# Key and query projections of the next block between the last transposes of an MLP, one wait per weight, and W1 and W2 in swapped places

### What is the reference?

```python
for i in range(NUM_BLOCKS):                      # 4 blocks, 4 heads of 128
    y = _cond_layer_norm(x, cond, s1_w[i], s1_b[i], b1_w[i], b1_b[i])
    y = _sparse_attention(y, src, dst, wq[i], bq[i], wk[i], bk[i], wv[i], bv[i], wo[i], bo[i])
    x = x + y
    y = _cond_layer_norm(x, cond, s2_w[i], s2_b[i], b2_w[i], b2_b[i])
    y = jax.nn.relu(y @ m_w1[i] + m_b1[i]) @ m_w2[i] + m_b2[i]
    x = x + y
...
q = (x @ wq + bq).reshape(N, H, Dh) * Dh ** (-0.5)
k = (x @ wk + bk).reshape(N, H, Dh)
```

### What was edited?

W2 takes the second place of the weight buffer and W1 the third. Each weight gets a semaphore, and its user waits for it alone; the output projection also waits for the attention output pair by pair. VectorE splits the next head's weights one tile earlier, after the last W1 matmul. TensorE runs the six pieces of the next block's key and query projections between and behind the last two transposes of E, in the order key 0, key 1, (last transpose), query 0, query 1, key 2, query 2. The signal for key and the one for the first query piece are now given together, after key 2. The projections ahead of the first block stand before the loop and keep their order.

```diff
-        Wo, W1, W2 = (w3[:, j] for j in range(3))
+        Wo, W2, W1 = (w3[:, j] for j in range(3))
...
-                for j, w in enumerate(("wo", "m_w1", "m_w2")):
-                    if j == 1:
-                        sp.wait_ge(s["qk"], NT * NH * i + NT * NH)
+                def block_weight(j, w, s_):
                     sp.dma_start(w3[:, j], A["L0_gnn_" + w][ds(i, 1)].rearrange("o (k p) d -> p (o k) d", p=P)
-                                 ).then_inc(s["mlpw_in"], 16)
-                sp.dma_start(stack[0:KK], stack_dram[:, ds(6 * i + 2, 6), :]).then_inc(s["mlpw_in"], 16)
+                                 ).then_inc(s_, 16)
+                block_weight(0, "wo", s["wo_in"])
+                sp.dma_start(stack[0:KK], stack_dram[:, ds(6 * i + 2, 6), :]).then_inc(s["wo_in"], 16)
                 sp.dma_start(b1c[:, :], A["L0_gnn_m_b1"][ds(i, 1)].rearrange("o (k p) -> p (o k)", p=P)
-                             ).then_inc(s["mlpw_in"], 16)
+                             ).then_inc(s["w1_in"], 16)
+                sp.wait_ge(s["qk"], NT * NH * i + NT * NH)
+                block_weight(2, "m_w1", s["w1_in"])
+                block_weight(1, "m_w2", s["w2_in"])
...
-                act.wait_ge(s["mlpw_in"], 80 * i + 96)
...
+                        if q == 0:
+                            act.wait_ge(s["w1_in"], 32 * i + 32)
...
+            def kq_piece(n, b):
+
+                m, dst = ((1, ps_s), (0, ps_t))[n]
+                return project(dst[:, 512 * b:512 * b + YCHUNKS[b][1] * TR], m, b)
...
+            pe.wait_ge(s["y_low"], NT)
+            for n in range(2):
+                kq_proj(0, n)
...
-                pe.wait_ge(s["y_low"], NT * (i + 1))
-                for n in range(2):
-                    kq_proj(i * NH, n)
...
-                pe.wait_ge(s["mlpw_in"], 80 * i + 96)
-                pe.wait_ge(s["ot_ready"], NP * NH * i + NP * NH)
+                pe.wait_ge(s["wo_in"], 32 * i + 48)
...
                         t = st["A"]
+                        if t % 2 == 0:
+                            pe.wait_ge(s["ot_ready"], NP * NH * i + NP * (NH - 1) + t // 2 + 1)
...
                         pe.wait_ge(s["lnT_ready"], nb + LNQ["A", 2 * q + 1] + 1)
+                        if q == 0:
+                            pe.wait_ge(s["w1_in"], 32 * i + 32)
...
                         t = st["D"]
+                        if t == 0:
+                            pe.wait_ge(s["w2_in"], 16 * i + 16)
...
+                        if st.get("E") == NT - 2:
+                            pe.wait_ge(s["w_split"], 2 * NH * (i + 1) + 1)
+                            pe.wait_ge(s["y_low"], NT * (i + 1) + YCHUNKS[1][0] + YCHUNKS[1][1])
+                            kq_piece(0, 0)
+                            pe.wait_ge(s["x_added"], NLN * (i + 1))
+                            kq_piece(0, 1)
+                        if st.get("E") == NT - 1:
+                            kq_piece(1, 0)
+                            pe.wait_ge(s["y_low"], NT * (i + 1) + NT - 1)
+                            kq_piece(1, 1)
+                            pe.wait_ge(s["y_low"], NT * (i + 1) + NT)
+                            kq_piece(0, 2).then_inc(s["proj"], 2)
+                            kq_piece(1, 2).then_inc(s["proj"], 1)
...
-                                if t == NT - 3:
+                                if t == NT - 4:
+                                    dve.wait_ge(s["w1_ps"], NP * (i + 1))
                                     split_qk(i * NH + NH)
                                     split_v(i * NH + NH)
```

More of the change, by code:

```diff
@@ L273, in graph_kernel @@
         wqk_in wv_in x_out0 x_out1 x_out2 x_out3 y_low w_hi w_split proj proj_ev proj_lo vproj vT_ready v_t v_ready qk scored negmax exped probs_t pt_ready pv r_ps r_ready rden_ready
-        ot_ready mlpw_in stats std y_ready cond_ps ln_t lnT_ready wo_ps x_added w1_ps h_ready
+        ot_ready wo_in w1_in w2_in stats std y_ready cond_ps ln_t lnT_ready wo_ps x_added w1_ps h_ready
         x0_in0 x0_in1 x0_in2 x0_in3 fin_x fin_std x1_ready x1_out base_in rg_tab rg_idx rg_in0 rg_in1 rg_in2 rg_in3 rg_in4 rg_nd rg_oh rg_coef rg_ps rg_acc yt_zero
@@ L394, in _ @@
             sp.wait_ge(s["wstack_out"], 16 * len(WEIGHT_PART) * (NB + 1))
-            sp.dma_start(stack[0:KK, 4:6, :], stack_dram[:, 0:2, :]).then_inc(s["mlpw_in"], 16)
+            sp.dma_start(stack[0:KK, 4:6, :], stack_dram[:, 0:2, :]).then_inc(s["wo_in"], 16)
             def head_weights(g, i, h):
@@ L814, in _ @@
             pe.wait_ge(s["condS_in"], 16 * len(COND_PART))
-            pe.wait_ge(s["mlpw_in"], 16)
+            pe.wait_ge(s["wo_in"], 16)
             def first_transposed(n):
@@ L827, in _, with project, kq_proj @@
             first_transposed(NT - 1)
-            with pe.Fori(0, NB) as i:
[L830 to L850, removed]
+            def project(o_, m, b):
+                t0, tn = YCHUNKS[b]
+                for k in range(KC):
+                    hi = yT_hi[:, k, t0 * TR:(t0 + tn) * TR]
+                    lo = yT_lo[:, t0 // 2:(t0 + tn) // 2, k, :]
+                    mm(o_, w_hi[:, m, k, :], hi, k == 0, False)
+                    mm(o_, w_hi[:, m, k, :], lo, False, False)
+                    last = mm(o_, w_lo[:, m, k, :], hi, False, k == KC - 1)
+                return last
+            def kq_piece(n, b):
+                m, dst = ((1, ps_s), (0, ps_t))[n]
+                return project(dst[:, 512 * b:512 * b + YCHUNKS[b][1] * TR], m, b)
+            def kq_proj(g, n):
+                if n == 0:
+                    pe.wait_ge(s["w_split"], 2 * g + 1)
+                for b in range(len(YCHUNKS)):
+                    last = kq_piece(n, b)
+                    if n == 1 and b == 0:
+                        last.then_inc(s["proj"], 1)
+                last.then_inc(s["proj"], 1)
+            pe.wait_ge(s["y_low"], NT)
+            for n in range(2):
+                kq_proj(0, n)
+            with pe.Fori(0, NB) as i:
                 def v_transposes(g, b):
@@ L1228, in around_blocks @@
                 dve.wait_ge(s["x1_ready"], t + 1)
-            dve.wait_ge(s["mlpw_in"], 16)
+            dve.wait_ge(s["wo_in"], 16)
             split_qk(0)
```

### What did one profiled run look like?

One profiled execution on the slowest core, in us unless ns is written; L12 is line 12 of the kernel. 1 busy time (PEld: TensorE's weight loads), 2 busy tenths in 40 slices (PEclk: granted clock), 3 DMA queues, 4 the chain that ended last, 5 costly groups with the idle time before them and its releaser, 6 DMA issues. The chain is left out here.

```text
span 2582.8 us, 37856 instructions
## 1 busy us (share of the span) xinstructions
PE 2331.5 (90%) x12852; PEld 1795.8 (70%) x12853; DVE 1229.2 (48%) x2584; ACT 738.4 (29%) x1025; POOL 427.9 (17%) x494
## 2 busy tenths in 40 slices
PE   1777499999989999998999999899999959999998
PEld 0667388887558888655888865588886546666664
DVE  7878843334554333454443346434334544445442
ACT  0121144443115444311444431244442120010000
POOL 5555551000000000000000000000000035444440
PEclk9988699999999999999999999999999989999999
DMA  1211010003000000300000030000015144444441
GB/s 23 86 28 32 3 15 13 12 3 108 16 26 13 12 12 15 96 21 22 13 12 12 22 89 21 22 13 12 12 42 171 42 132 134 122 114 132 117 127 41
DMA packets 84557, 126.72 MB, mean 49 GB/s; under 512 B 20233, under 2 KB 45867, under 8 KB 84249
## 3 DMA queue, kind: packets, MB, share of 16 engines
q1 hardware_dynamic: 63033, 71.78, 9.4%
q0 software_dynamic: 21376, 53.14, 7.9%
HBM read 109.10 MB, written 18.08 MB: 49 GB/s over the span
## 5 line engine op out<-in xcount | busy, mean ns | idle before, releaser
L748 PE MATMUL ps<-hbuf 128*125 128x125 bf16 (+2 forms) x5200 | 714.4, 293 | 73.6 <-DVE hbuf L1146 32.6
L748 PEld LDWEIGHTS ps<-hbuf 128*125 128x125 bf16 (+2 forms) x5200 | 632.8, 177 | 185.9 <-issue 82.6
L1271 DVE CUSTOM_DVE_ANT_0 hbuf<-ps,arena 125x1250 f32<-125x1250 f32 x160 | 233.5, 1459 | 335.2 <-PE ps L748 335.2
L652 ACT ACTIVATE hbuf<-hbuf,small 125x1250 f32<-125x1250 f32 x160 | 214.2, 1339 | 340.6 <-DVE small L1276 340.6
L556 POOL CAST idx<-ed 128x5 int32 x40 | 8.1, 203 | 1714.6 <-DMA x_dram<-xs 1701.5
L562 POOL DMA_INDIRECT hbuf<-x_dram,idx x200 | 193.3, 967 | 218.1 <-PE ps L748 180.6
L748 PE MATMUL ps<-y_hi,w_hi 128*128 128x500 f32 (+1 forms) x576 | 213.5, 371 | 13.3 <-DVE y_lo L1200 11.1
L664 ACT ACTIVATE hbuf<-ps 125x1250 f32<-125x1250 f32 x160 | 194.7, 1217 | 45.3 <-PE ps L910 44.4
L748 PE MATMUL ps<-y_lo,w_hi 128*128 128x500 f32 (+1 forms) x576 | 205.7, 357 | 0.0
L748 PE MATMUL ps<-y_hi,w_lo 128*128 128x500 f32 (+1 forms) x576 | 205.7, 357 | 0.0
L910 PEld LDWEIGHTS ps<-ident,hbuf 125*125 125x125 f32 x1600 | 196.9, 188 | 6.7
(11 more groups left out here) (180 smaller groups left out, 2735.5 us busy)
## 6 DMA issues: line engine op xcount, KB each, us to landing
xs<-x_dram SPq DMA_DIRECT2D x4, 2500.0 KB
x_dram<-xs SPq DMA_DIRECT2D x40, 250.0 KB
w<-in_L_gnn_m_w SPq DMA_DIRECT2D x8, 1024.0 KB
arena<-in_L_gnn_bases SPq DMA_DIRECT2D x8, 1024.0 KB, 13.8
hbuf<-in_L_gnn_wq SPq DMA_DIRECT2D x16, 256.0 KB
hbuf<-in_L_gnn_wk SPq DMA_DIRECT2D x16, 256.0 KB
hbuf<-in_L_gnn_wv SPq DMA_DIRECT2D x16, 256.0 KB
w<-in_L_gnn_wo SPq DMA_DIRECT2D x4, 1024.0 KB
```

What stands on the lines that cost most here:

```text
L652: act.activation(S[0:TR, t % 2], S[0:TR, t % 2], ACT.Exp, bias=nmx[:, t:t + 1], scale=SCALE, accum_out=den[:, t:t + 1]).then_inc(s["exped" ...
L748: return pe.matmul(o_, l_, r_, start=start, stop=stop)
L1271: dve.tensor_tensor_reduce(out=S[0:TR, t % 2], in0=ps_s[0:TR, 0:N], in1=Lb[:, t, :], scale=1.0, scalar=-3.0e38, op0=ALU.add, op1=ALU.max, ...
```

### What were the times without the change?

| what | value |
|---|---|
| time, median of 3 runs | 2591.37 us (2589.91 to 2598.06) |
| the profiled execution's own time | 2584.97 us |
| span of the profile | 2582.8 us |
| TensorE matmul busy | 2331.5 us (90%) |
| VectorE busy | 1229.2 us (48%) |
| ScalarE busy | 738.4 us (29%) |
| mean granted TensorE clock | 0.971 of full speed |

### Did it help?

Run time went down by 0.5%.

The changed kernel takes 2578.26 us (median of 5 runs, 2577.45 to 2579.72) against 2590.49 us (5 runs, 2587.94 to 2598.06) for the kernel before: a ratio of 0.995 with a 95% interval of 0.9934 to 0.9965, which is 9 to 17 us less.

What follows compares the result with a forecast made beforehand. The prediction took TensorE to bound both stretches, the MLP starts and the borders. 14 us less at the MLP starts and 7 us more at three borders made 7 us less: 2585 us, range 2575 to 2595.

Steps and rivals of the forecast that it cites:

- 14 us won at the starts of the MLP stages: At the four MLP starts: the 9.2 us of stops and 5 us of slow matmuls go, together 14 us less.
- within 0.3%: Whole kernel: time within 0.3% of the kernel before, chance 0.45; faster by more had 0.40, slower by more 0.15.
- the 7 us of the borders: At the three borders between blocks: later scores and some slow matmuls cost 7 us in all.
- all 9.2 us should go: At the MLP starts: TensorE's stop until b1 has landed, 9.2 us over four blocks, disappears entirely.
- I count 5 of the 6.7 us: First eight matmuls after each MLP-start stop: up to 1.7 us more goes per block if the clock stays up; 5 counted.
- 2 to 3 us worse, 7 us for three: Each border between blocks: scores wait longer and some matmuls run slow, 2 to 3 us worse, 7 us for three.
- The start of the projections: At a border: key and query projections start 1.6 us earlier, when the last two low parts begin.
- a new stop of 2.75 us: Ahead of a block's first scores: scores wait about 3 us, 2 us later than before.
- The slow matmuls that I put behind this new stop: Behind the stop ahead of the first scores: some slow matmuls, counted within the 2 to 3 us per border.
- stands behind nearly everything: At a border: evacuating key and first query, released 1.4 us before the projections end, makes the scores wait about 3 us.

### Why the prediction held, and where its steps were off

I forecast 2585 us (2575 to 2595), 7 us less: 14 us won at the starts of the MLP stages, 7 us lost at the borders between blocks. It became 2578.26 us, 12.2 us less: the direction held and the range too, but I had given "within 0.3%" the largest chance and the kernel became 0.5% faster. The 14 us held as a sum, as the waits alone gave 14.0 us by the medians; the term that missed is the 7 us of the borders, which cost about 4.

**Main cause.** At each of the four MLP starts TensorE stood still until the last of the loads requested behind W1 and W2 had landed, 9.2 us in all. The change requests the conditioning stack (612 KB) and the bias b1 (2 KB) before it waits for the last scores, and lets TensorE go on as soon as the output projection's weight Wo and the stack are there. With these waits and this order of loads alone, the kernel took 2577.52 us, as little as the whole change; with the new borders alone it took 2595.35 us, 3.8 us above the kernel before.

**What of it did the work.** With only the two requests moved ahead of the score wait, and the one wait for everything kept, the kernel was 9.3 us faster (ratio 0.9964, interval 0.995 to 0.9978). The separate semaphores and the pairwise wait for the attention output give the rest: the first output projection begins 0.72 us earlier per block than in that kernel (4.55 against 5.27 us after the last attention matmuls began), 2.9 us in all. Moving b1 alone gave nothing (2591.29 us): the stop then ended with the stack's load instead, 8.8 us in all. The two big weights were not late. In the trace after, W1 and W2 were requested at 1057.7 and 1058.2 and landed 7.8 us after the later request, at 1066.0, while the attention matmuls ran until about 1070. With stack and b1 queued behind them, as before the change, they landed 8.4 us after their request at the latest (in the trace with the new borders alone); in the kernel before, with requests at 1055.9 and 1056.4, that would be 1064.8 by my estimate, ahead of the end of the attention matmuls at 1068.3.

**The stop for the loads: "all 9.2 us should go".** They went, and a little more: first scores to first output projection became 12.1 us shorter over the four blocks. With the waits alone it was 10.0 us. The other 2.1 us come from the new borders: the value projections of a new block no longer wait about half a microsecond for the last low parts of the query, because all six evacuations of key and query out of PSUM now end at 1229.1, while the first scores are still being computed.

**The slow matmuls behind that stop: "I count 5 of the 6.7 us".** Not shown. The first group is the eight matmuls of the first output projection behind the stop. I took about three of the four to run slow, as the one I had read did (5.28 for 3.60 us). In the trace of the kernel before only that one was slow, which is 1.7 us. Across the traces of three kernels that keep the stop, 6 of 12 first groups took 4.9 to 5.3 us, all six behind stops of 2.4 to 3.2 us; across the four kernels that have no stop or one of 0.5 us, 0 of 16 did. The waits alone gave 14.0 us by the medians (10 to 17 us by the interval) where the stops are 9.2 us, so there is room for my 5 us. But with the stop filled by 8 added matmuls none of 4 first groups was slow, and the kernel took 2588.02 us (ratio 0.9993, 0.9983 to 1.0004), at the most 4.4 us less. So that the sum of 14 us came out is in part luck. The Trainium skill's page "TensorE: Matmul & The Clock Gate", section "What's actually happening", states that the number of matmuls run at the lower clock differs from run to run of one kernel; no run here has two traces of one kernel, but two starts of one trace differ so: behind a stop of 2.73 us the first group took 3.60 us, behind one of 2.75 us it took 5.28.

**The borders: "2 to 3 us worse, 7 us for three".** The sign was right, the size too large. With the new borders alone the kernel was 3.8 us slower (ratio 1.0013, 1.0004 to 1.0023). Put on top of the new waits they made 0.7 us by the medians (2578.26 against 2577.52 us), within the spread of the runs. The traces give 2.0 us more per border with slow matmuls taken out, 6.1 us in three, and 2.1 us back in the value projections, which I had left out: 4.0 us. The start of the projections came as I had worked out: counted from the first output projection of the block they began 1.3 us earlier in blocks 1 and 3, where I had 1.6. They waited 7.0 us in one stop for the low part of the values of tile 7, which VectorE makes and which now lies behind the weight split and the last layer norm. Ahead of the first scores a new stop of 2.75 us appeared (forecast about 3). The slow matmuls that I put behind this new stop are not there: the first three took 0.83, 0.74 and 0.73 us at a granted clock of 1.00 of full speed. Slow ones stand behind the stop of 7.0 us, eight to ten per border, but the stops of 3.0 to 3.6 us of the kernel before had 7 to 14 behind them too, so they are no new cost.

**The cause I gave for the new stop: the evacuation of key and query "stands behind nearly everything".** Mostly wrong, and the good size of the forecast is luck. With the third key piece projected ahead of the second query piece the evacuation of key and first query ended together with the projections, but a stop of 1.36 to 1.71 us stayed, and the kernel took 2575.75 us, 2.5 us below the whole change. What stands there is the branch that turns TensorE's loop over the blocks. In the whole change it took 3.3 to 3.9 us and began 1.6 us before the last projection matmul began, so 1.9 to 2.5 us of the 2.75 us would be there with an evacuation that costs nothing; the evacuation ends last and adds the other 0.3 to 0.8 us. My sum put the loop's turn at nothing. In the kernel before it cost nearly nothing: the projections stood at the head of the loop, the branch took 3.3 to 3.6 us, and it ended at 1214.76 at the second border, where the last low part was ready at 1214.71. The new order put the projections ahead of the branch, and so brought it out from under that wait.

**What stays open.** How the 14 us of the waits divide between the stops and the clock. Part of the distance between medians (12.2 us) and traces (7.2 us from the first conditioning matmul to the graph layer) is that the profiled execution of before was 5.5 us quicker than its median. What the slower executions spend stands in no kept trace. The granted clock falls with them: among 21 runs of the kernel before the quickest (2585.78 us) was granted 0.969 of full speed and the slowest (2599.92 us) 0.964. That fits spells at the lower clock, of which the first groups can be only a part, as the kernel with the filled stop still ran from 2583.46 to 2593.25 us in 12 runs, against 2576.34 to 2579.61 us in 5 with the waits alone.

### What carries over to other kernels?

A row that names the load which ended a wait names the one that came last, not always the culprit: moving that load alone uncovered the next and gave nothing, while moving both loads that had no reason to be late gave 9 us. Before splitting a wait into several semaphores, look at the order of the requests; whatever has its memory free early is requested ahead of the wait that holds back the rest. And where work is moved from the head of a loop to its tail, ask what the loop's turn costs and what hid it: here the turn took over 3 us, had lain under the wait for the low parts, and came out in front of the first scores.

### What did the runs show of the hardware?

- At the MLP starts eight matmuls took 4.9 to 5.3 us in place of 3.60 behind six of eight stops of 2.4 to 3.2 us, and behind none of four stops of 0.8 to 1.9 us. At the borders the first projection matmuls started about 0.42 us apart in place of 0.23 behind all 24 stops of 3.0 to 7.0 us in the eight traces, 7 to 15 of them each time; the granted clock was 0.50 of full speed there (the lower level, 1.2 GHz) from 1209.07 to 1212.98 in the trace after, and 1.00 (2.4 GHz) from 1213.41 on. Elsewhere in the kernel before, a group of 32 took 8.71 in place of 7.03 us behind one stop of 1.87 us and 7.03 behind two others like it, and nothing was slow behind the three stops of 2.75 us at the borders after. So stops of 1.9 to 3.2 us were followed by matmuls below full speed in some cases and not in others.
- The branch that turns TensorE's loop over the blocks took 3.3 to 3.9 us in all 24 turns of the eight traces, and 0.08 us where the loop was left. In each of the 24 a packet of 16 KB on the instruction queue started 0.9 to 1.6 us after the branch. Where nothing else was waited for, the first matmul of the next round started 0.4 to 0.5 us behind the branch. The Trainium skill's page "Runtime: NRT & Kernel Launch", section "Instruction fetch mechanics", states that a taken branch to instructions not at hand stalls the engine for their fetch. The trace agrees, with the packet inside each branch of 3.3 to 3.9 us; no run here makes the loop's body shorter to see the branch without the fetch.
- b1, 2 KB, landed 16.0 to 17.1 us after its request in the three traces where it was queued behind Wo and the stack, and 12.3 to 13.9 us in the trace where it was queued behind W1, W2 and the stack; in the same traces W1 and W2, 1 MB each, landed 5.2 to 8.4 us after their requests. A load of 2 KB thus landed later than one of 1 MB. No run shows b1 with nothing ahead of it, so how much of its time is the queue is not separated.
